# Attention products spread over a step's six score units, their turn moved to the step's end, and the turned maxima moved into the second scores' banks

## The chip, the core and the metric

The kernel runs on one core of one Trainium2 chip. The metric is the device time of one execution, in microseconds; three runs of the kernel before gave 324.05, 320.26 and 324.3 us, median 324.05 us. One execution was profiled. The engines are named as in the profile: PE (TensorE), DVE (VectorE), ACT (ScalarE), POOL (GpSimd) and SP (SyncE, which here only issues transfers).

## What is computed

Four sequences (B) of 512 tokens (T) and 256 features (D) go through layer norm; causal attention with 16 heads of 16 features and a feed-forward block in eight-bit precision both read the normed rows, and both are added to the input.

```python
xn = _layernorm(x)                        # x: (4, 512, 256)
q, k, v = proj(Wq), proj(Wk), proj(Wv)    # 16 heads of 16, q and k rotated
att = jnp.einsum('bhqd,bhkd->bhqk', q, k) / math.sqrt(hd)
att = jax.nn.softmax(att + mask, axis=-1)               # causal mask
out = jnp.einsum('bhqk,bhkd->bhqd', att, v)
x = x + out.transpose(0, 2, 1, 3).reshape(B, T, D) @ Wo.T + ffn(xn)
```

## The kernel before

Until about 158 us the kernel norms the rows, projects q, k and v, and runs the feed-forward block. From there to the end it runs the attention in 16 steps (STEPS): four sequences, four groups of four heads each (n // G is the sequence, n % G the group). This attention phase is what the change touches.

Scores are computed twice. The first scores (s1, line 946) are laid out with the queries on the partitions, so that DVE can reduce a row's maximum (reduce_max, line 708). The negated maxima are split in two parts on POOL (split_max, lines 442 and 444), turned on PE by a transpose (turn_max, line 972), copied by ACT into m_t (turned_max, line 575), and sent by SP (store_max, line 318) as extra rows into q_st. The second scores (s2, line 1083) have the keys on the partitions; with those extra rows the maximum is already subtracted, and ACT takes the exponential straight out of PSUM into probs (line 592). POOL clears the masked part (select, line 433). The attention products (pv, line 1114) multiply probs with v; one extra column of ones gives the denominators. DVE turns the products (turn_pv, line 818) and inverts the denominators (line 820), POOL divides (normalise, line 451), every second step DVE turns two groups back (turn_back, line 841), and ACT and POOL split that into a high and a low part (attn_hi, line 580; attn_lo, line 459). Once a sequence is done, PE projects it with Wo (project_pair, line 1122), DVE adds it to res (add_attention, line 852) and SP stores it.

The work is software-pipelined over the steps. In PE's loop pass n the six units u of PAIRS (two with query tile 3, two with tile 2, one each with tiles 1 and 0) each issue the first scores of step n + 3 and the second scores of step n + 1, interleaved; between the units stand the attention products of step n and the turned maxima of step n + 2. This document calls the six units of a pass S0 to S5, the attention products by query tile pv3 to pv0 (512, 384, 256 and 128 columns wide), and the maximum reductions of the units r0 to r5. Even and odd steps differ in turn_back, attn_hi and attn_lo, which run when n is even.

PSUM has eight banks. The first scores use two buffers of two banks, pair_x and pair_y, in turns. The order of these turns is the list pair_order: buffer k of the list is pair k % 2, and nobody may fill it before the entry two places earlier has been read (s_free). Besides the six units of a step the list also holds the turned maxima and the two halves of a Wo projection (y). The second scores go round three further banks (S2_BANK), freed by the exponentials; the eighth bank holds the attention products.

The order on each engine is written out by hand in its loop over n and u. In the kernel before, PE runs pv3 after S0, pv2 and then the turned maximum after S1, pv1 and pv0 after S2, and nothing after S3, S4 and S5; both halves of a Wo projection stand in one step (n % 4 = 1), behind S2 and S3. DVE turns the products between r4 and r5, and turns back behind r1. ACT copies attn_hi behind the exponentials of S3. SP waits, pass by pass, for the second scores of a step (the stacks q_st and k_st of the group are then free), loads the next sequence's stacks there (lines 307 and 309), and then waits for the turned maximum. PE waits for both transfers at the head of a pass.

## Time and profile before

| what | before |
|---|---|
| median of three runs | 324.05 us (320.26 to 324.3) |
| the profiled execution | 323.45 us, of which the span is 321.6 us |
| PE, DVE, ACT, POOL busy, share of the span | 80%, 77%, 56%, 37% |
| mean granted TensorE clock | 0.904 of 2.4 GHz |
| a usual attention step | 8.62 us |
| a step with the Wo projection of a sequence | 12.03 us |

The busy shares are means over the whole span, and the matmul ends behind PE's share are modelled. In the attention phase PE and DVE are both busy most of the time, and neither all of it; so the rows below are read by step: which engine waits, at which unit, and for whom. Step starts are taken as the start of the first second-score matmul of S0.

### The profile page before, as it was taken

The numbers are of one execution on the slowest core, as the hardware profiler recorded it, in microseconds if no ns is written. First come the engines' busy times: TensorE is split into PE (matmuls) and PEld (weight loads), VectorE is DVE, ScalarE is ACT, GpSimd is POOL, SyncE is SP. The second block draws the span as 40 slices with busy tenths as digits, with TensorE's granted clock in tenths as the row PEclk, the third lists the DMA queues.
The fourth block names the chain that finished last, engine by engine and source line by source line (L and its number), as shares of the span: only waits on it lengthen the run. The fifth ranks groups of instructions, "written<-read, shape, count | busy, mean of one in ns | idle before, by whom it ended". The sixth has DMA issues, their size and how long they took to land.

```text
span 321.6 us, 5657 instructions
## 1 busy us (share of the span) xinstructions
PE 257.5 (80%) x2072; PEld 155.8 (48%) x2080; DVE 246.1 (77%) x379; ACT 179.0 (56%) x333; POOL 118.4 (37%) x185
## 2 busy tenths in 40 slices
PE   0564587799779779967789889899888998889983
PEld 0452365477457547634453344445444464444543
DVE  2999879879959988799865688786878758885315
ACT  2777619528715953430365567574676636777541
POOL 4744743114214311120022445434364513646350
PEclk9956969989979999995857799899999899999979
DMA  6950000154996515400005656534754317500101
GB/s 222 394 172 2 1 8 0 20 192 182 178 193 194 204 36 191 183 3 2 3 11 97 194 166 182 174 93 86 164 101 100 86 19 167 102 4 4 66 2 65
DMA packets 21395, 34.30 MB, mean 107 GB/s; under 512 B 1772, under 2 KB 8556, under 8 KB 21368
## 3 DMA queue, kind: packets, MB, share of 16 engines
q1 hardware_dynamic: 21368, 33.94, 37.8%
q8 instruction: 17, 0.28, 0.4%
q14 instruction: 10, 0.08, 0.1%
HBM read 18.94 MB, written 14.68 MB: 105 GB/s over the span
## 4 chain that ended last, share of the span: by engine, by line
PE 48%; DVE 33%; ACT 8%; issue 7%; POOL 1%; DMA 1%; DVEq 0%; SPq 0%; ACTq 0%; POOLq 0%
PE pair_u L1114 12%; DVE m_neg L708 9%; PE pair_g L1083 8%; ACT probs L592 5%; PE pair_u L1083 4%; PE pair_x L913 4%; DVE big L735 3%; DVE prod L728 3%; PE pair_x L1122 3%; DVE summed L741 3%; PE pair_x L981 2%; DVE hl L756 2%; PE pair_y L946 2%; PE pair_x L946 2%; PE pair_y L981 2%
## 5 line engine op out<-in xcount | busy, mean ns | idle before, releaser
L592 ACT ACTIVATE probs<-pair_g 128x512 f32<-128x512 f32 (+2 forms) x128 | 63.1, 532 | 29.4 <-PE pair_g L1083 28.8
L433 POOL TENSOR_SCALAR_AFFINE_SELECT probs<-probs 128x512 f32<-128x512 f32 x64 | 40.6, 635 | 95.2 <-ACT probs L592 95.2
L708 DVE TENSOR_REDUCE m_neg<-pair_y 128x2 f32<-128x768 f32 (+3 forms) x48 | 49.5, 1031 | 17.9 <-PE pair_y L933 17.7
L1083 PE MATMUL pair_g<-q_st,k_st 50*128 50x512 f32 (+3 forms) x160 | 51.9, 392 | 13.9 <-DVE m_neg L708 10.0
L708 DVE TENSOR_REDUCE m_neg<-pair_x 128x2 f32<-128x1024 f32 (+3 forms) x45 | 46.7, 1037 | 9.9 <-PE pair_x L933 9.6
L405 POOL TENSOR_TENSOR qk<-rot 128x512 f32<-128x512 f32 x16 | 23.6, 1473 | 77.2 <-DVE rot L682 77.2
L1114 PE MATMUL pair_u<-probs,v_st 128*32 128x128 f32 (+3 forms) x512 | 49.5, 488 | 0.1
L592 ACT ACTIVATE probs<-pair_u 128x512 f32<-128x512 f32 x64 | 33.5, 523 | 20.2 <-PE pair_u L1083 17.7
L1083 PEld LDWEIGHTS pair_g<-q_st,k_st 50*128 50x128 f32 x160 | 26.9, 196 | 29.1 <-issue 12.3
L946 PE MATMUL pair_y<-k_st,q_st 48*128 48x384 f32 (+3 forms) x128 | 36.8, 389 | 3.1 <-DVE hl L756 2.1
L946 PE MATMUL pair_x<-k_st,q_st 48*128 48x128 f32 (+3 forms) x122 | 33.5, 388 | 0.8 <-DVE m_neg L708 0.8
L1083 PE MATMUL pair_u<-q_st,k_st 50*128 50x512 f32 (+2 forms) x96 | 29.8, 364 | 2.2 <-ACT probs L592 2.2
L513 ACT COPY v_all<-pair_x 128x256 f32<-128x256 f32 x16 | 5.9, 368 | 40.1 <-PE pair_x L914 40.1
L913 PE MATMUL pair_x<-w_qkv_h,xn_t_h 128*128 128x512 f32 x32 | 16.2, 505 | 14.4 <-DVE xn_t_l L628 9.3
L1083 PEld LDWEIGHTS pair_u<-q_st,k_st 50*128 50x128 f32 x96 | 16.4, 197 | 19.6 <-DVE m_neg L708 7.8
L946 PEld LDWEIGHTS pair_y<-k_st,q_st 48*128 48x128 f32 x128 | 19.0, 199 | 3.8 <-DVE hl L756 2.3
L995 PE MATMUL pair_g<-xn_t,w_gu 128*128 128x512 bf16 x56 | 16.1, 397 | 5.8 <-DVE w_gu L665 5.4
L946 PEld LDWEIGHTS pair_x<-k_st,q_st 48*128 48x128 f32 x122 | 17.9, 202 | 2.0 <-DVE m_neg L708 1.2
L519 ACT ACTIVATE gate<-pair_g 128x1024 bf16<-128x1024 f32 x16 | 16.4, 1026 | 4.0 <-PE pair_g L995 4.0
L818 DVE STREAM_TRANSPOSE pv_t<-pair_u 128x512 f32<-128x512 f32 (+1 forms) x17 | 11.4, 673 | 8.0 <-PE pair_u L1114 8.0
L1114 PEld LDWEIGHTS pair_u<-probs,v_st 128*32 128x32 f32 x512 | 12.6, 113 | 9.8 <-issue 2.5
L995 PE MATMUL pair_u<-xn_t,w_gu 128*128 128x512 bf16 x64 | 17.3, 395 | 0.0
(134 smaller groups left out, 587.8 us busy)
## 6 DMA issues: line engine op xcount, KB each, us to landing
q_scr<-hl SPq DMA_DIRECT2D x24, 256.0 KB
k_scr<-hl SPq DMA_DIRECT2D x24, 256.0 KB
q_st<-q_scr SPq DMA_DIRECT2D x32, 192.0 KB, 4.5
k_st<-k_scr SPq DMA_DIRECT2D x32, 192.0 KB, 4.9
res<-L_attn_x SPq DMA_DIRECT2D x4, 512.0 KB, 3.5
out<-res SPq DMA_DIRECT2D x3, 512.0 KB, 3.4
w_raw_gu<-L_ffn_w_gating SPq DMA_DIRECT2D x2, 512.0 KB, 5.4
w_raw_gu<-L_ffn_w_gating SPq DMA_DIRECT2D x1, 1024.0 KB, 8.6
```

Source lines behind the costliest of these rows:

```text
L405: pool.tensor_tensor(qk[k % 2][:], rot1[k % 2][:], rot2[k % 2][:], ALU.add).then_inc(s_qk, 1)
L433: pool.affine_select(diag, diag, [[0, HG], [1, P]], ALU.is_ge, 0.0, base=0, channel_multiplier=-1).then_inc(s_sel, 1)
L519: act.activation(gate[k % 2][:], pair_g[:], ACT.Gelu_apprx_tanh).then_inc(s_gel, 1)
L592: act.activation(probs[(n + 1) % 2][tile][:, 2 * o + p:2 * o + p + nh, :], bank[S2_BANK[v % 3]][:, 0:nh * w].rearrange("p (h q) -> p h q", ...
L708: dve.tensor_reduce(heads, scores, AX.X, ALU.max, negate=True).then_inc(s_free[b], 1)
L818: dve.transpose(turned, bank[PV_BANK][:, tokens]).then_inc(s_pvt, 1)
L913: pe.matmul(bank[0][:], tokens, w_qkv[b][:, c, 0:2 * D], **flags)
L946: pe.matmul(pair[buffer("s1", n, u)][:, o, hh * w:(hh + 1) * w], q_st[g][part, p + hh, tile * P:(tile + 1) * P], k_st[g][part, p + hh, 0:w ...
L981: last = pe.matmul(bank[banks[k]][:, 0:D], act8[:, m, k * P:(k + 1) * P], w_dn8[:, m, :], start=(m == 0), stop=(m == FM - 1))
L995: done = pe.matmul(pair[:, o, :], w_gu8[:, w, c, m * P:(m + 1) * P], xn_t8[:, c, :], start=(c == 0), stop=(c == C - 1))
L1083: done = pe.matmul(bank[S2_BANK[v % 3]][:, hh * w:(hh + 1) * w], k_st[g][part, p + hh, j * P:(j + 1) * P], q_st[g][part, p + hh, j * P:T], ...
L1114: last = pe.matmul(bank[PV_BANK][32 * h:32 * h + 32, j * P:T], v_st[n % 2][:, j, h, :], probs[n % 2][tile][:, h, :], start=(j == 0), stop= ...
```

## The change

Nothing that is computed changes; the same instructions run in another order and partly in other banks.

- The attention products are spread: pv3 behind S1, pv2 behind S2, pv1 behind S4, pv0 behind S5. DVE turns them behind r5 (it was behind r4).
- The turned maxima leave pair_order. From step 1 on they take turns in the three banks of the second scores: the new list small_order has 13 entries a step, two per unit and the maximum behind S1, and entry k waits for the reader of entry k - 3 (an exponential, or ACT's copy of a maximum). The semaphores s_mt and s_mte stand for "turned" and "copied".
- pair_order so alternates pair_x and pair_y over the six units alone, except where a Wo half takes a turn.
- The two halves of a Wo projection move to the ends of two successive steps (n % 4 = 1 and 2), each behind pv0, and DVE adds each there. attn_t has two copies. SP stores the sequence two passes later.
- DVE turns back behind r3 (was r1); ACT runs attn_hi behind the exponentials of S5 (was S3); POOL divides at the head of its pass (was behind the third select) and runs attn_lo at its end.

```diff
         for n in range(-1, STEPS):
             for u in range(NP):
                 if n + 3 < STEPS:
                     pair_order.append(("s1", n + 3, u))
-                if u in (2, 3) and n > G and n % G == 1:
-                    pair_order.append(("y", n // G - 1, u - 2))
-                if u == 1 and n + 2 < STEPS:
-                    pair_order.append(("max", n + 2, 0))
+            if n > G and n % G in (1, 2):
+                pair_order.append(("y", n // G - 1, n % G - 1))
...
+        small_order = []
+        for n in range(STEPS):
+            for u in range(NP):
+                small_order += [(n, u, 0), (n, u, 1)]
+                if u == 1 and n + 1 < STEPS:
+                    small_order.append(("max", n + 1))
...
+            return bank[S2_BANK[small_place[key] % 3]]
...
@@ SP
-                if i > 0 and g == 1:
+                if i > 0 and g == G - 1:
                     store_y(i - 1)
@@ POOL
+                if n >= 1:
+                    normalise(n - 1)
+                if n + 1 < STEPS:
                     for tile, exps in TILE_EXPS[:3]:
                         select(n + 1, tile, exps)
-                if n > 0 and n % 2 == 0:
-                    attn_lo((n - 2) // G, (n - 2) % G // 2)
-                if 0 <= n < STEPS - 1:
-                    normalise(n)
                 if n + 3 < STEPS:
                     split_max(n + 3)
                 if n + 1 < STEPS:
                     select(n + 1, *TILE_EXPS[3])
+                if n > 0 and n % 2 == 0:
+                    attn_lo((n - 2) // G, (n - 2) % G // 2)
@@ ACT
-                    if u == 3 and n > 0 and n % 2 == 0:
+                    if u == NP - 1 and n > 0 and n % 2 == 0:
                         attn_hi((n - 2) // G, (n - 2) % G // 2)
@@ DVE
-                    if u == 1 and n > 0 and n % 2 == 0:
+                    if u == 3 and n > 0 and n % 2 == 0:
                         turn_back((n - 2) // G, (n - 2) % G // 2)
-                    if u in (2, 3) and n > G and n % G == 1:
-                        add_attention(n // G - 1, u - 2)
-                    if u == 4 and 0 <= n < STEPS - 1:
-                        turn_pv(n)
+                if 0 <= n < STEPS - 1:
+                    turn_pv(n)
+                if n > G and n % G in (1, 2):
+                    add_attention(n // G - 1, n % G - 1)
@@ PE
+            def small_room(*key):
+                at = small_place[key]
+                if at >= 3:
+                    earlier = small_order[at - 3]
+                    if earlier[0] == "max":
+                        pe.wait_ge(s_mte, earlier[1])
+                    else:
+                        pe.wait_ge(s_exp, NX * earlier[0] + 2 * earlier[1] + earlier[2] + 1)
...
-                        for tile in {0: (3,), 1: (2,), 2: (1, 0)}.get(u, ()):
+                        for tile in {1: (3,), 2: (2,), 4: (1,), 5: (0,)}.get(u, ()):
                             pv(n, tile)
-                    if u in (2, 3) and n > G and g == 1:
-                        pe.wait_ge(s_atl, C * i)
-                        project_pair(i - 1, u - 2)
                     if u == 1 and n + 2 < STEPS:
                         turn_max(n + 2)
+                if n > G and g in (1, 2):
+                    project_pair(i - 1, g - 1)
```

What this does to PE's order around the turned maximum and S2. Before, from pv2 (probs_2) over the turned maximum, which is written into pair_y, and the eight matmuls of S2, to pv1 and pv0:

```order
L1114 MATMUL pair_u<-probs_2,v_st 32x384 x4
L972 MATMUL pair_y<-ident,m_parts 32x128
L1083 MATMUL pair_g<-q_st,k_st 128x384
L946 MATMUL pair_x<-k_st,q_st 128x384
L1083 MATMUL pair_u<-q_st,k_st 128x384
L946 MATMUL pair_x<-k_st,q_st 128x384
L931 MATMUL pair_x<-mask_b,pick_b 128x128
L933 MATMUL pair_x<-mask_b,pick_b 128x64
L931 MATMUL pair_x<-mask_b,pick_b 128x128
L933 MATMUL pair_x<-mask_b,pick_b 128x64
L1114 MATMUL pair_u<-probs_1,v_st 32x256 x4
L1114 MATMUL pair_u<-probs_0,v_st 32x128 x4
```

The same place after the change, from pv3 (probs_3) over the turned maximum, now in a bank of the second scores, and S2, to pv2:

```order
L1146 MATMUL pair_u<-probs_3,v_st 32x512 x4
L1011 MATMUL pair_u<-ident,m_parts 32x128
L1115 MATMUL pair_g<-q_st,k_st 128x384
L971 MATMUL pair_x<-k_st,q_st 128x384
L1115 MATMUL pair_g<-q_st,k_st 128x384
L971 MATMUL pair_x<-k_st,q_st 128x384
L956 MATMUL pair_x<-mask_b,pick_b 128x128
L958 MATMUL pair_x<-mask_b,pick_b 128x64
L956 MATMUL pair_x<-mask_b,pick_b 128x128
L958 MATMUL pair_x<-mask_b,pick_b 128x64
L1146 MATMUL pair_u<-probs_2,v_st 32x384 x4
```

S2 now takes the pair buffer that S0 used, not the one that S1 used, and one block of products instead of two stands behind it. DVE's order in an even step before, from r1 to r5 (L708 are the reductions, L841 the turn back, L818 and L820 the turn of the products and the inverse denominators):

```order
L708 TENSOR_REDUCE m_neg1<-pair_x 128x2
L841 STREAM_TRANSPOSE attn<-divided 128x512
L708 TENSOR_REDUCE m_neg1<-pair_x 128x2
L708 TENSOR_REDUCE m_neg1<-pair_y 128x2
L708 TENSOR_REDUCE m_neg1<-pair_x 128x4
L818 STREAM_TRANSPOSE pv_t0<-pair_u 128x512
L820 RECIPROCAL denom0<-pv_t0 128x16
L708 TENSOR_REDUCE m_neg1<-pair_y 128x4
```

And an even step after, from r1 to the inverse denominators:

```order
L732 TENSOR_REDUCE m_neg1<-pair_y 128x2
L732 TENSOR_REDUCE m_neg1<-pair_x 128x2
L732 TENSOR_REDUCE m_neg1<-pair_y 128x2
L865 STREAM_TRANSPOSE attn<-divided 128x512
L732 TENSOR_REDUCE m_neg1<-pair_x 128x4
L732 TENSOR_REDUCE m_neg1<-pair_y 128x4
L842 STREAM_TRANSPOSE pv_t0<-pair_u 128x512
L844 RECIPROCAL denom0<-pv_t0 128x16
```

The reductions now read pair_x and pair_y strictly in turns; the turn back stands behind r3 and the turn of the products behind r5.

## Rows read from the trace of the kernel before

**Rows 1.** Busy time by stretch: four single attention steps, then the last ones.
```profile
core 0: us, PE busy (x) PEld busy (x) DVE busy (x) ACT busy (x) POOL busy (x), PEclk, DMA share, GB/s
188.70:197.33 8.63, 7.82 (x89) 3.90 (x90) 7.53 (x10) 6.06 (x14) 3.53 (x8) 1.00 0.61 192
197.33:205.95 8.62, 7.59 (x91) 3.84 (x91) 6.92 (x9) 5.88 (x14) 5.28 (x10) 1.00 0.61 183
205.95:215.83 9.88, 9.36 (x89) 4.22 (x90) 7.52 (x10) 6.06 (x14) 3.54 (x8) 0.83 0.47 135
...
215.83:227.86 12.03, 10.83 (x113) 6.88 (x114) 8.26 (x11) 5.96 (x14) 5.29 (x10) 1.00 0.41 86
...
292.56:302.30 9.74, 8.98 (x76) 5.59 (x74) 3.68 (x7) 5.73 (x15) 4.98 (x10) 1.00 0.01 3
302.30:309.04 6.74, 5.90 (x48) 2.80 (x49) 1.68 (x3) 5.75 (x14) 3.34 (x6) 1.00 0.23 78
```

**Rows 2.** Timeline of PE, the odd step from 197.33: start, us, [idle before <-releaser].
```profile
197.33 0.46 PE L1083 MATMUL pair_g<-q_st,k_st 50*128 50x512 f32 x1 [0.21 <-ACT probs L592]
...
198.10 1.06 PE L1114 MATMUL pair_u<-probs,v_st 128*32 128x512 f32 x8
199.09 0.50 PE L1083 MATMUL pair_u<-q_st,k_st 50*128 50x512 f32 x1
...
199.87 0.85 PE L1114 MATMUL pair_u<-probs,v_st 128*32 128x384 f32 x8
200.65 0.28 PE L972 MATMUL pair_x<-ident,m_parts 128*32 128x128 f32 x1
201.27 0.44 PE L1083 MATMUL pair_g<-q_st,k_st 50*128 50x384 f32 x1 [0.33 <-DVE m_neg L708]
...
201.92 0.86 PE L1114 MATMUL pair_u<-probs,v_st 128*32 128x256 f32 x16
...
204.49 0.32 PE L1083 MATMUL pair_g<-q_st,k_st 50*128 50x128 f32 x1
...
205.95 0.47 PE L1083 MATMUL pair_g<-q_st,k_st 50*128 50x512 f32 x1 [0.62 <-DVE m_neg L708]
```

**Rows 3.** Timeline of DVE, the same step, from r2 to r5.
```profile
202.04 0.96 DVE L708 TENSOR_REDUCE m_neg<-pair_y 128x2 f32<-128x768 f32 x1 [0.82 <-PE pair_y L933]
203.47 0.96 DVE L708 TENSOR_REDUCE m_neg<-pair_x 128x2 f32<-128x768 f32 x1 [0.47 <-PE pair_x L933]
204.46 1.23 DVE L708 TENSOR_REDUCE m_neg<-pair_y 128x4 f32<-128x1024 f32 x1
205.60 0.71 DVE L818 STREAM_TRANSPOSE pv_t<-pair_u 128x512 f32<-128x512 f32 x1
206.51 0.63 DVE L708 TENSOR_REDUCE m_neg<-pair_x 128x4 f32<-128x512 f32 x1
```

**Rows 4.** Busy time by stretch: three low spells, and the stretch ahead of the second.
```profile
179.60:183.10 3.50, 3.50 (x20) 0.93 (x24) 1.83 (x3) 1.72 (x4) 1.81 (x5) 0.51 0.80 259
...
203.40:206.80 3.40, 2.71 (x38) 1.73 (x40) 3.26 (x5) 2.57 (x7) 1.39 (x3) 1.00 0.51 130
206.80:210.20 3.40, 3.40 (x20) 0.95 (x24) 1.81 (x3) 1.71 (x4) 1.81 (x5) 0.53 0.78 240
...
254.60:258.10 3.50, 3.50 (x20) 0.92 (x23) 1.93 (x3) 1.79 (x4) 2.54 (x6) 0.52 0.99 200
```

**Rows 5.** Timeline of SP: a pass's first load; then k_st's loads, issue to landing.
```profile
205.18 0.55 SPq L307 DMA_DIRECT2D q_st<-q_scr  x1
...
207.67 2.04 SPq L309 DMA_DIRECT2D k_st<-k_scr  x1
...
DMA to landing us min/median/max: 3.7/4.8/5.8
```

**Rows 6.** Timeline of PE before the first step: S2 behind its turned maximum.
```profile
162.76 0.69 PE L1083 MATMUL pair_g<-q_st,k_st 50*128 50x384 f32 x1 [1.01 <-DVE m_neg L708]
```

**Rows 7.** Chain that ended last: the last step's attention products.
```profile
309.11 4.03 PE pair_u L1114 x32
```

More of the change, by code:

```diff
@@ L141, in build @@
             attn = sb("attn", [P, T], at=pb)
-            attn_t = [sb(f"attn_t_{part}", [P, C, T], F32R, at=pb) for part in "hl"]
+            attn_t = [[sb(f"attn_t{n}_{part}", [P, C, T], F32R, at=pb) for part in "hl"] for n in range(2)]
             pv_t = [sb(f"pv_t{n}", [P, T], at=pb) for n in range(2)]
@@ L314, in store_max @@
                 g = n % G
-                sp.wait_ge(s_free[buffer("max", n, 0)], earlier("max", n, 0) + 1)
+                if n == 0:
+                    sp.wait_ge(s_free[buffer("max", 0, 0)], earlier("max", 0, 0) + 1)
+                else:
+                    sp.wait_ge(s_mte, n)
                 for a in range(2):
@@ L572, in turned_max @@
             def turned_max(n):
-                b = buffer("max", n, 0)
-                act.wait_ge(s_pair, filled("max", n, 0))
-                act.copy(m_t[:], pair[b][0:2 * HG * TT, 0, 0:P]).then_inc(s_free[b], 1)
+                if n == 0:
+                    b = buffer("max", 0, 0)
+                    act.wait_ge(s_pair, filled("max", 0, 0))
+                    act.copy(m_t[:], pair[b][0:2 * HG * TT, 0, 0:P]).then_inc(s_free[b], 1)
+                else:
+                    act.wait_ge(s_mt, n)
+                    act.copy(m_t[:], small_bank("max", n)[0:2 * HG * TT, 0:P]).then_inc(s_mte, 1)
             def attn_hi(i, c, tokens=slice(0, T)):
+                if c == 0 and i >= 2:
+                    act.wait_ge(s_pair, filled("y", i - 2, 1))
                 act.wait_ge(s_atn, C * i + c + 1 + (tokens.start > 0))
-                act.copy(attn_t[0][:, c, tokens], attn[:, tokens]).then_inc(s_ate, 1)
+                act.copy(attn_t[i % 2][0][:, c, tokens], attn[:, tokens]).then_inc(s_ate, 1)
             turned_max(0)
@@ L965, in s1 @@
                 s1_masks(n, u)
+            def small_room(*key):
[4 more added lines that the diff above has]
+                        pe.wait_ge(s_mte, earlier[1])
+                    else:
+                        pe.wait_ge(s_exp, NX * earlier[0] + 2 * earlier[1] + earlier[2] + 1)
             def turn_max(n):
-                b, at = buffer("max", n, 0), earlier("max", n, 0)
                 pe.wait_ge(s_m, n + 1)
-                if at:
-                    pe.wait_ge(s_free[b], at)
-                pe.transpose(pair[b][0:2 * HG * TT, 0, 0:P],
-                             m_parts[n % 2][:].bitcast(F32).rearrange("p a h t -> p (a h t)"),
-                             ident[:]).then_inc(s_pair, 1)
+                if n == 0:
+                    b, s_done = buffer("max", 0, 0), s_pair
+                    pe.wait_ge(s_free[b], earlier("max", 0, 0))
+                    turned = pair[b][0:2 * HG * TT, 0, 0:P]
+                else:
+                    small_room("max", n)
+                    turned, s_done = small_bank("max", n)[0:2 * HG * TT, 0:P], s_mt
+                pe.transpose(turned, m_parts[n % 2][:].bitcast(F32).rearrange("p a h t -> p (a h t)"),
+                             ident[:]).then_inc(s_done, 1)
             def down(i, k, banks=DOWN_BANK):
@@ L1117, in pv, with project @@
                     last.then_inc(s_pv, 1)
-            def project(dst, t, c, first, last):
+            def project(dst, i, t, c, first, last):
                 for n, (a, b) in enumerate(PARTS):
-                    done = pe.matmul(dst, attn_t[a][:, c, t * P:(t + 1) * P], w_o[b][:, c, :], start=(first and n == 0),
-                                     stop=(last and n == C), skip_group_check=True)
+                    done = pe.matmul(dst, attn_t[i % 2][a][:, c, t * P:(t + 1) * P], w_o[b][:, c, :],
+                                     start=(first and n == 0), stop=(last and n == C), skip_group_check=True)
                 return done
@@ L1155, in _ @@
             for t in range(TT):
-                project(pair[b][:, t // 2, D * (t % 2):D * (t % 2) + D], t, 0, t % 2 == 0, False)
+                project(pair[b][:, t // 2, D * (t % 2):D * (t % 2) + D], B - 1, t, 0, t % 2 == 0, False)
             for t in range(TT):
@@ L1159, in _ @@
                     pe.wait_ge(s_atl_end, t // 2 + 1)
-                done = project(pair[b][:, t // 2, D * (t % 2):D * (t % 2) + D], t, 1, False, True)
+                done = project(pair[b][:, t // 2, D * (t % 2):D * (t % 2) + D], B - 1, t, 1, False, True)
                 if t % 2:
```

34 lines of the change are left out of this document (19 added, 15 removed).

## Prediction

> **What bounds the kernel now.** I read the busy time by step first, then PE's timeline of one odd step with the waits in brackets, then DVE's timeline of the same step. The steps are alike: 8.62 us in the odd step from 197.33, 8.63 in the even one before it [rows 1]. Neither engine fills that time: DVE is busy 6.92 us in the odd step and 7.53 in the even one. PE's busy share has modelled ends, so I add its work from start to start [rows 2]: S0 0.77, pv3 0.99, S1 0.78, pv2 0.78, the turned maximum 0.28, S2 0.65, pv1 and pv0 together 0.78 (as many columns as pv2), S3 and S4 the rest of 2.57 until S5 starts, 1.79, less at most 0.24 (S5 starts 0.06 after r3 ends at 204.43, so it waited for r3 [rows 3]), S5 1.46 less the 0.62 in brackets, 0.84. The sum is 7.66, or 7.42 without S5's wait; I take 7.4.
>
> So a step is neither PE's sum nor DVE's but a hand-over in which each waits for the other, at three places. S2 waits 0.33 for r1, because the turned maximum stands between S1 and S2 in the turns of the pair buffers and S2 gets S1's buffer [rows 2]; then DVE, done with r1, waits 0.82 until S2 is filled [rows 3]. r3 comes 0.47 late, because pv1 and pv0, 0.78 us, stand between S2 and S3 [rows 2, 3]. And the next step's S0 waits 0.62 for DVE, since S3, S4 and S5 follow each other with no products between them while the turn of the products, 0.71, stands between r4 and r5 [rows 2, 3].
>
> **A usual step after the change.** Put S0 at 0 and use the same pieces. S1 0.77, pv3 1.55, turned maximum 2.54, S2 2.82, pv2 3.47, S3 4.25, S4 4.8, pv1 5.8, S5 6.3, pv0 7.1, next S0 7.4. I split 0.78 of pv1 and pv0 by their 256 and 128 columns into 0.52 and 0.26. A reduction can start about 0.85 after its unit's start, as now (202.04 against 201.27, 0.77) [rows 2, 3]. DVE then has: r5 of the step before until about 0.4, the turn until 1.1, the inverse until 1.3, r0 until 2.5, r1 3.7, r2 4.5, r3 6.0, r4 7.2. Every release is ahead of its use: S1 needs r5 (0.4 against 0.77), pv3 the turn (1.1 against 1.55), S2 now r0 (2.5 against 2.82), S3 r1 (3.7 against 4.25), S4 r2 (4.5 against 4.8), S5 r3 (6.0 against 6.3), next S0 r4 (7.2 against 7.4). The odd step is PE's own 7.4. In even steps the turn back, a transpose of the form of the products' turn, 0.71 [rows 3], now stands between r3 and r4, so r4 ends at about 7.75 and S0 waits for it: 7.75. What r5 and the turn lose there is back by S2.
>
> ACT, 5.9 to 6.1 us a step [rows 1], stays below both, and the third bank's turns hold: the exponential three places back ends at least 0.05 us before each second score in this walk, tightest at S4. The copy of the maximum is PE's wait for nobody, since entry k + 3 after it is S3's first score 1.1 us later. attn_hi moves from between the exponentials of S3 and S4 to behind those of S5, where it delays the next S0's exponentials by about 0.2 and no bank. POOL has 3.5 to 5.3 us of work in a step [rows 1]: with division ahead of the selects it divides about 2 us into the pass, and the turn back reads at 6. These moves I cost at nothing; were POOL's cover gone, the turn back would hold r4 and so S0.
>
> Steps 0 to 12 are usual steps, 6 odd and 7 even: 6 x (8.62 - 7.4) + 7 x (8.63 - 7.75) = 13.5 us less. The margins are a tenth or two, and I expect small losses in some: 0.1 a step, 1.3 back.
>
> **Wo.** A step with both halves takes 12.03 against 8.62 [rows 1], so 3.4 for two halves, PE's own products. After it each half stands at a step's end behind pv0. DVE then waits about 0.8 for the half, adds (some 0.7, as long as the turn), and r0 follows as S0 fills; S1, which needs the half's buffer, comes 0.77 behind S0. So 1.65 to 1.75 twice: no gain, no loss.
>
> **Transfers.** SP starts a pass's loads when the second scores are through, 0.77 before the next S0 (205.18 against 205.95), and in the busiest pass the last load, issued at 207.67, landed up to 5.8 us later, 8.3 after the first issue [rows 5]. S0 after the change comes about 0.15 sooner behind the last second scores, so this lands near 7.7 of a 7.4 us step: I put 0.5 us for that one pass and nothing for the others, where 1.75 of issuing and 4.8 of landing end near 6.0.
>
> **The clock.** In 203.4 to 206.8 PE ran at 2.4 GHz, 2.71 of 3.40 us busy with scores and no attention product; from 206.8 it was granted 0.53, the 1.2 GHz level, for 3.4 us [rows 4]. That step took 9.88, so a fall costs 1.25 us [rows 1]. Three usual steps have such a spell, at 179.6, 206.8 and 254.6 [rows 4]. After the change no stretch of PE longer than S0 and S1 (1.55 us) or S3 and S4 is without products, so I take two of the three away: 2.5 us. Bounds: nothing to 3.8. The Trainium skill (TensorE: Matmul & The Clock Gate, section "Why this matters for your kernels") ties a fall in the middle of a kernel to a long idle gap of the engine; here PE never waited longer than 0.62 us in the step before the fall, so by that rule the falls are not this schedule's doing and would stay: the sum would be 2.5 us higher. The row speaks against it as the cause here.
>
> **The two ends.** Before step 0 S2 waits 1.01 for a reduction because of the turned maximum [rows 6]; S2 now needs an earlier one: 1.0 less. Steps 13 and 14 take 9.74 and 6.74 [rows 1], the first with both Wo halves (3.3). With a half each, PE's pieces without first scores and with 1.7 of Wo come to about 7.4 a step: 1.6 less over both. The last products took 4.03 [rows 7] against 2.55 at 2.4 GHz (0.99 + 0.78 + 0.78), because the clock fell at 309; I take half of 1.5 back, 0.7. Before the attention phase nothing changes.
>
> **The sum**, against the profiled execution's own 323.45 (span 321.6 and 1.85 around it): -13.5 + 1.3 + 0.5 - 2.5 - 1.0 - 1.6 - 0.7 = -17.5, so 305.95, about 306. That execution stands 0.2% under the median, 324.05, so I let the number stand. A measurement of this kernel can tell about 2% from no change: under 317.6 counts as faster.
>
> **Rivals.**
> 1. The transfers set the step. If loads take their longest, 1.75 + 5.8 after an issue 0.6 ahead of S0 in passes that now stall none, every step with loads has a floor near 7.0; each 1 us that SP is stalled in issue lifts it by as much, to 8.0. The 12 passes that load would then gain 0.6 instead of 1.04: 311. For it: one load stalled SP 2.04 us in issue [rows 5]. Against it: median landing 4.8. Chance 0.13.
> 2. The turn at the step's end becomes the new wait. The products now end last, and r5, turn, inverse and r0 stand in a row ahead of S2 with 0.3 of margin. If r5 starts later than about 0.4 into the step, r0 is late for S2, and as S2's buffer is r0's, each of 13 steps loses what r0 is late. At 0.6 us a step, 8 us of the gain are gone: 314, and with the falls staying, 317. For it: DVE is at 7.5 of 7.75 in even steps. Against it: r0 would have to slip by twice its margin in odd steps as well. Chance 0.15.
> 3. The change doesn't do what it says: PE's own pieces are longer when they stand close (7.7 rather than 7.4, the upper end of the first part), so that odd steps gain 0.9 and even steps 0.8: 13 x 0.85 = 11, and 309. This I hold within the range of the likeliest.
>    The three falls of the clock may also all stay, since they came at S0 behind a wait of 0.62 that even steps keep in part: 308.5, 0.2 of the likeliest's chance. That is the rule of the Trainium skill's page "TensorE: Matmul & The Clock Gate" named above, worked out here.
> 4. Slower: the low clock becomes the usual state of the phase. The products are what PE did ahead of steps that kept 2.4 GHz; thinned out over the step they might keep it nowhere. The price is 1.25 a fall; with two falls in each of 13 steps 32 us come on top of a sum without the clock's term, 308.5 less the 3.8 that are there now: 337. It decides from about 14 falls, one a step, on. For it: PE fell without a long wait. Against it: in the Wo step, denser, the clock stayed at 1.00 [rows 1]. Chance 0.04.
>
> **How the numbers follow.** The likeliest has 0.68, with its own range 301 (all falls gone, margins hold) to 310. Rivals 1 and 2 reach to 317. I give 300 to 316, which leaves out rival 4, the worse half of rival 2 and a better case than my walk. Faster by over 2%: all of the likeliest, nearly all of rival 1, two thirds of rival 2, together 0.90, less 0.07 for what I have not seen: 0.83. Within 2%: 0.12, the rest of rival 2 and most of the unseen; slower: rival 4 and a little, 0.05.
>
> **What would show it.** Odd steps near 7.4 and even ones near 7.75 between two S0 starts; no bracket before S2 in PE's timeline, and r2 and r3 without 0.82 and 0.47 ahead of them; in even steps a wait of S0 for r4 of about 0.4. The clock at 1.00 in all steps but one. It would be wrong if S2 or S0 waited for DVE in odd steps too (rival 2), if PE waited for a transfer at a pass's head (rival 1), or if PEclk stood below 0.9 through the phase (rival 4).

## Result, and the profile after

The kernel after takes 304.67 us (median of four runs, 304.44 to 306.7) against 323.56 us before (four runs, 320.26 to 324.3): a ratio of 0.948, 95% interval 0.942 to 0.954, 5% faster. Medians here count all runs; ratios and intervals count only a kernel's fast runs, since some executions of the same kernel take over 1.5% longer than its fastest. The profiled execution took 304.87 us with a span of 303.1, so 18.5 us of span are gone. Busy time of the kernel after by stretch: usual steps (even, odd, even), the two steps with half a Wo projection each, steps 13 and 14, and everything from 171.4 on.

```profile
core 0: us, PE busy (x) PEld busy (x) DVE busy (x) ACT busy (x) POOL busy (x), PEclk, DMA share, GB/s
183.14:191.23 8.09, 7.74 (x93) 3.75 (x90) 7.44 (x10) 6.09 (x14) 3.85 (x8) 1.00 0.66 206
191.23:198.89 7.66, 7.66 (x89) 3.75 (x89) 6.80 (x9) 5.82 (x14) 5.04 (x9) 1.00 0.69 199
198.89:206.99 8.10, 7.75 (x94) 3.76 (x90) 7.44 (x10) 6.09 (x15) 3.85 (x8) 1.00 0.56 173
206.99:216.28 9.29, 9.29 (x101) 5.22 (x101) 8.13 (x11) 5.82 (x14) 6.00 (x12) 1.00 0.55 119
216.28:225.79 9.51, 9.38 (x103) 5.25 (x103) 8.17 (x10) 6.21 (x14) 3.78 (x9) 1.00 0.47 91
275.77:284.12 8.35, 7.62 (x67) 3.95 (x63) 2.57 (x6) 6.21 (x14) 6.20 (x12) 1.00 0.02 4
284.12:292.24 8.12, 7.39 (x62) 3.85 (x61) 2.28 (x4) 5.95 (x13) 3.48 (x6) 1.00 0.00 0
171.40:303.10 131.70, 123.60 (x1349) 64.65 (x1345) 102.24 (x131) 86.77 (x197) 64.58 (x121) 1.00 0.43 109
```

Against [rows 1], an odd step fell from 8.62 to about 7.68 (7.66 to 7.70) and an even one from 8.63 to 8.10. In the odd step none of PE's matmuls waits for DVE any more; by the view it is busy for all of its 7.66 us, but matmul ends are modelled, and short waits for ACT hide in that, as the weight loads below show. From 171.4 to the end the clock is 1.00; none of the falls of [rows 4] is left.

The odd step on PE, against [rows 2]; then those of its weight loads that wait; then DVE's r2 and r3, against [rows 3]:

```profile
191.23 0.47 PE L1115 MATMUL pair_g<-q_st,k_st 50*128 50x512 f32 x1 [0.32 <-DVE m_neg L732]
...
192.92 1.06 PE L1146 MATMUL pair_u<-probs,v_st 128*32 128x512 f32 x8
193.91 0.28 PE L1011 MATMUL pair_u<-ident,m_parts 128*32 128x128 f32 x1
194.13 0.44 PE L1115 MATMUL pair_g<-q_st,k_st 50*128 50x384 f32 x1
...
197.19 0.64 PE L1146 MATMUL pair_u<-probs,v_st 128*32 128x256 f32 x8
...
198.54 0.43 PE L1146 MATMUL pair_u<-probs,v_st 128*32 128x128 f32 x8
198.89 0.50 PE L1115 MATMUL pair_u<-q_st,k_st 50*128 50x512 f32 x1
```

```profile
192.38 0.18 PEld L1115 LDWEIGHTS pair_g<-q_st,k_st 50*128 50x128 f32 x1 [0.31 <-ACT probs L616]
196.57 0.18 PEld L1115 LDWEIGHTS pair_u<-q_st,k_st 50*128 50x128 f32 x1 [0.19 <-ACT probs L616]
197.76 0.18 PEld L1115 LDWEIGHTS pair_g<-q_st,k_st 50*128 50x128 f32 x1 [0.41 <-DVE m_neg L732]
```

```profile
194.89 0.96 DVE L732 TENSOR_REDUCE m_neg<-pair_x 128x2 f32<-128x768 f32 x1 [0.21 <-PE pair_x L958]
196.33 0.96 DVE L732 TENSOR_REDUCE m_neg<-pair_y 128x2 f32<-128x768 f32 x1 [0.47 <-PE pair_y L958]
```

S2 at 194.13 has no bracket any more, and S0 at 198.89 has none. S0 at 191.23, which ends the even step, still waits 0.32 for r4. DVE's wait ahead of r2 fell from 0.82 to 0.21; the 0.47 ahead of r3 is unchanged, but it is now idle time of an engine that bounds nothing in an odd step. Inside S1 PE now waits for an exponential (192.38); its wait for one inside S4 (196.57) was there before the change too, 0.19 at 203.72. The 0.41 at 197.76 lies beside pv1 and costs nothing.

The last products, against [rows 7], take 2.29 us (they start at 292.24 and the next row on PE at 294.53) instead of 4.0:

```profile
292.24 2.36 PE L1146 MATMUL pair_u<-probs,v_st 128*32 128x512 f32 x32
```

### The profile page after: what moved, and what is told of

Read it like the earlier page. It is cut to its first block, busy times and chain, and to the rows that moved or that the text cites. A ratio compares the mean times of both kernels' runs of the same rounds, so it can differ in the third digit from the quotient of the medians.

```text
span 303.1 us, 5666 instructions
## 1 busy us (share of the span) xinstructions
PE 248.4 (82%) x2080; PEld 148.7 (49%) x2080; DVE 245.7 (81%) x379; ACT 178.6 (59%) x333; POOL 119.3 (39%) x185
## 4 chain that ended last, share of the span: by engine, by line
PE 55%; DVE 30%; issue 8%; ACT 4%; POOL 1%; DMA 1%; DVEq 0%; SPq 0%; ACTq 0%; POOLq 0%
PE pair_u L1146 13%; PE pair_g L1115 10%; PE pair_u L1115 4%; DVE m_neg L732 4%; PE pair_x L938 4%; DVE prod L752 3%; DVE big L759 3%; PE pair_y L971 3%; DVE summed L765 3%; DVE hl L780 2%; PE pair_x L971 2%; PE pair_x L1019 2%; PE pair_x L1154 2%; DVE rot L703 2%; PE pair_y L1019 2%
## 5 line engine op out<-in xcount | busy, mean ns | idle before, releaser
L732 DVE TENSOR_REDUCE m_neg<-pair_x 128x2 f32<-128x768 f32 (+3 forms) x47 | 51.1, 1086 | 7.9 <-PE pair_x L958 6.8
L1115 PE MATMUL pair_g<-q_st,k_st 50*128 50x128 f32 (+3 forms) x170 | 52.9, 384 | 4.8 <-ACT probs L616 2.3
L732 DVE TENSOR_REDUCE m_neg<-pair_y 128x2 f32<-128x1024 f32 (+3 forms) x46 | 45.2, 982 | 8.8 <-PE pair_y L958 7.6
L1146 PE MATMUL pair_u<-probs,v_st 128*32 128x128 f32 (+3 forms) x512 | 48.0, 452 | 0.0
L616 ACT ACTIVATE probs<-pair_u 128x512 f32<-128x512 f32 (+1 forms) x64 | 33.8, 528 | 10.5 <-PE pair_u L1115 9.9
L971 PE MATMUL pair_y<-k_st,q_st 48*128 48x128 f32 (+3 forms) x124 | 34.7, 381 | 3.3 <-DVE hl L780 2.1
L971 PE MATMUL pair_x<-k_st,q_st 48*128 48x256 f32 (+3 forms) x126 | 35.9, 390 | 0.8 <-DVE m_neg L732 0.8
L1115 PE MATMUL pair_u<-q_st,k_st 50*128 50x512 f32 (+3 forms) x86 | 28.8, 376 | 0.5 <-ACT probs L616 0.5
L971 PEld LDWEIGHTS pair_y<-k_st,q_st 48*128 48x128 f32 x124 | 18.5, 196 | 4.0 <-DVE hl L780 2.3
L1115 PEld LDWEIGHTS pair_u<-q_st,k_st 50*128 50x128 f32 x86 | 14.9, 193 | 9.5 <-issue 4.0
L971 PEld LDWEIGHTS pair_x<-k_st,q_st 48*128 48x128 f32 x126 | 18.5, 196 | 2.0 <-DVE m_neg L732 1.0
L539 ACT CAST up<-pair_u 128x1024 bf16<-128x1024 f32 x16 | 16.2, 1010 | 0.0
```

The lines of the kernel that those rows point to most:

```text
L539: act.copy(up[k % 2][:], pair_u[:]).then_inc(s_upc, 1)
L616: act.activation(probs[(n + 1) % 2][tile][:, 2 * o + p:2 * o + p + nh, :], small_bank(n + 1, u, o)[:, 0:nh * w].rearrange("p (h q) -> p h ...
L732: dve.tensor_reduce(heads, scores, AX.X, ALU.max, negate=True).then_inc(s_free[b], 1)
L971: pe.matmul(pair[buffer("s1", n, u)][:, o, hh * w:(hh + 1) * w], q_st[g][part, p + hh, tile * P:(tile + 1) * P], k_st[g][part, p + hh, 0:w ...
L1115: done = pe.matmul(small_bank(n, u, o)[:, hh * w:(hh + 1) * w], k_st[g][part, p + hh, j * P:(j + 1) * P], q_st[g][part, p + hh, j * P:T], ...
L1146: last = pe.matmul(bank[PV_BANK][32 * h:32 * h + 32, j * P:T], v_st[n % 2][:, j, h, :], probs[n % 2][tile][:, h, :], start=(j == 0), stop= ...
```

## Experiments

A profiled execution differs from another by up to 2.2 us before the attention phase, where the work of all these kernels is the same: pass -1 started between 156.04 and 158.23 us in all these profiles. So the table gives beside the median the phase alone, from S0 of pass -1 to the end of the span, in the profiled execution. Low spells are those that begin after step 0.

| kernel | median us | phase us | odd, even step | low spells |
|---|---|---|---|---|
| before | 321.86 to 324.57 | 163.65 | 8.62, 8.63 | 4 |
| after; again | 304.67; 305.75 | 146.8; 146.4 | 7.68, 8.10 | 0; 0 |
| maxima only | 318.73 | 157.5 | 8.24, 8.22 | 3 |
| spread only | 312.16 | 154.3 | 8.06 to 8.40, 8.79 | 0 |
| Wo in one step | 307.37 | 147.6 | 7.68, 8.09 | 0 |
| turn back behind r2; again | 305.02; 305.50 | 145.6; 146.7 | 7.70, 7.70 | 1; 0 |
| and S1's score last; again | 304.85; 303.04 | 144.6; 145.4 | 7.59, 7.60 | 0; 1 |
| turn back, pv0 behind S3 | 304.55 | 146.0 | 7.82, 7.83 | 0 |
| turn back, pv1 behind S5 | 306.48 | 146.1 | 7.71, 7.74 | 0 |
| after, all products behind S2 | 335.67 (one) | 175.7 | 8.65 to 9.12 without a fall | 10 |

The two single spells begin at 298 and 299 us, under the last Wo projection, and cost 0.7 and 0.2 there (its twelve products 2.43 and 2.01 us instead of 1.71).

**Each half of the change alone.** In the first kernel only the banks of the turned maxima are those of the kernel after; in the second all but these. The waits and semaphores that follow from it are not shown.

```diff
 # maxima only: the kernel before, and
-                if u == 1 and n + 2 < STEPS:
-                    pair_order.append(("max", n + 2, 0))
+                if u == 1 and n + 1 < STEPS:
+                    small_order.append(("max", n + 1))
 # spread only: the kernel after, with the two pair_order lines back
```

> The kernel before with one part of the change: the turned maxima take turns in the three banks of the second scores; products, turn of the products, turn back and both Wo halves stay where they were. Theory (two parts, each frees another hand-over): S2 no longer waits 0.33 us for r1, so some 0.3 to 0.4 us a step, 13 steps, and 1.0 in pass -1 are gained, but S3, S4, S5 and the next S0 still follow each other without products, so S0's wait for r4 (0.62) and r3's 0.47 stay: usual steps near 8.25, 316 to 319 us. Theory of the clock (a long stretch of PE without attention products lets the clock fall): low spells inside the phase stay, two to four of them, mean clock near 0.90. Rival one (the maxima's bank alone makes the gain): 305 to 308 us. Rival two (the maxima make none of it): 322 to 324.

> The kernel after with the turned maxima put back into the turns of the pair buffers; products spread over the units, turn of the products at the end, Wo halves in two steps stay. Theory: S2 takes S1's buffer again and waits for r1, which ends some 0.4 to 0.65 us behind the maximum; 13 steps lose that, and pass -1 loses 1.0: 310 to 314 us, steps of 8.1 to 8.4. No fall of the clock inside steps 1 to 12, since the products are spread: granted clock 1.00 from the first step on. Rival one (the spread alone makes the gain): 304 to 306. Rival two (clock falls are chance): one to three low spells also here.

Maxima only: 318.73 us, 0.985 of before (0.980 to 0.990). Busy time of an odd step, and of two of its three low spells:

```profile
194.31:202.57 8.26, 7.53 (x89) 3.83 (x90) 6.95 (x9) 5.88 (x14) 5.29 (x10) 1.00 0.65 194
185.20:188.60 3.40, 3.40 (x22) 0.96 (x19) 1.64 (x2) 1.42 (x3) 1.93 (x5) 0.50 0.76 214
239.80:243.20 3.40, 3.40 (x20) 0.87 (x16) 1.74 (x3) 1.64 (x4) 1.69 (x5) 0.50 0.77 173
```

The step loses 0.38, about what S2 had waited; S0's wait for r4 is still there (0.65 at 202.57), and so are falls of the clock. Spread only: 312.16 us, 0.974 of before (0.970 to 0.977). PE's waits at S2 in one even step and at the next S0, then DVE's wait for S2:

```profile
188.15 0.44 PE L1088 MATMUL pair_g<-q_st,k_st 50*128 50x384 f32 x1 [0.63 <-DVE m_neg L712]
...
193.31 0.47 PE L1088 MATMUL pair_g<-q_st,k_st 50*128 50x512 f32 x1 [0.32 <-DVE m_neg L712]
```

```profile
188.92 0.96 DVE L712 TENSOR_REDUCE m_neg<-pair_x 128x2 f32<-128x768 f32 x1 [0.83 <-PE pair_x L938]
```

S2 waits for r1 again, now 0.63, since the turn of the products has made r1 later; an even step is even slower than before (8.79 against 8.63). So in a step the halves need each other: the spread moves the turn ahead of r0, and only the maxima's new banks allow S2 to run on r0 and not on r1. Of the phase's 16.9 us the maxima alone bring 6.2, the spread alone 9.4, and 1.3 come only with both (most of the clock's part is in the spread's share; the maxima alone had one spell fewer than before). Both times came within the forecast of the hand-over theory, though the even step of the spread alone lies above its 8.1 to 8.4; the rivals by which one half makes all of it are out.

**Wo halves in one step again.** PE's part of the edit; the turns, the additions and the store follow it.

```diff
-                if n > G and g in (1, 2):
-                    project_pair(i - 1, g - 1)
+                if n > G and g == 1:
+                    project_pair(i - 1, 0)
+                    project_pair(i - 1, 1)
```

> The kernel after with both Wo halves again in one step (behind pv0 of the step with n % 4 = 1, one after the other), their two additions behind the turn of the products. Theory (Wo is PE's own products and costs the same in one place as in two): the step with both takes 7.7 + 2.9 to 3.2, the even one after it 8.1; 304.5 to 306 us, no difference that can be told. Rival (the split is a part of the gain, because two additions in a row hold the next step's S0 and S1): 306.5 to 308, S0 or S1 waiting 0.7 us or more for an addition.

The step with both takes 10.74 and the one behind it 8.09, together 18.83; apart they take 9.29 and 9.51, together 18.80. So the split is worth nothing in a step. It is worth 0.8 us once, at the end (steps 13 and 14 take 17.29 instead of 16.47): with both halves in step 13, the last products have nothing ahead of them and wait for the turn of the products before; in the kernel after, the second half covers that wait. PE in this kernel:

```profile
294.94 2.36 PE L1147 MATMUL pair_u<-probs,v_st 128*32 128x512 f32 x32 [0.93 <-DVE pv_t L842]
```

The median, 307.37 (304.87 to 309.36), lies where the rival put it, but not by the rival's mechanism: no addition holds a step. This wait is 0.8 of it, and its profile began pass -1 later than most, at 158.18.

**The turn back behind r2.** One line on DVE, in the kernel after:

```diff
-                    if u == 3 and n > 0 and n % 2 == 0:
+                    if u == 2 and n > 0 and n % 2 == 0:
                         turn_back((n - 2) // G, (n - 2) % G // 2)
```

> The kernel after with the turn back of even steps moved from behind r3 to behind r2, where DVE waits 0.48 us for S3. Theory (even steps are 0.4 longer than odd ones because the turn back holds r4 and so the next S0): S0's wait of 0.32 for r4 goes, even steps 7.75 instead of 8.10, six or seven of them: 302 to 303 us. Rival (even steps are longer for PE's or ACT's own work, attn_hi in front of the next exponentials): 304.5 to 305, even steps stay at 8.0 or more. Second rival (r3 comes late instead and holds S5): 304.5 to 306, S5 waiting for m_neg.

Even and odd step of this kernel, then DVE in an even step:

```profile
184.19:191.88 7.69, 7.66 (x93) 3.70 (x89) 7.41 (x10) 5.69 (x14) 3.84 (x8) 1.00 0.68 215
191.88:199.59 7.71, 7.68 (x95) 3.71 (x91) 6.92 (x9) 6.21 (x15) 5.03 (x9) 1.00 0.68 206
```

```profile
203.29 0.96 DVE L732 TENSOR_REDUCE m_neg<-pair_x 128x2 f32<-128x768 f32 x1
204.16 0.70 DVE L865 STREAM_TRANSPOSE attn<-divided 128x512 f32<-128x512 f32 x1
204.79 0.92 DVE L732 TENSOR_REDUCE m_neg<-pair_y 128x2 f32<-128x768 f32 x1
205.71 1.23 DVE L732 TENSOR_REDUCE m_neg<-pair_x 128x4 f32<-128x1024 f32 x1
```

The turn now fills DVE's 0.48 of waiting for S3, r3 follows at once, and an even step is as long as an odd one. The theory held for the step, 0.40 less, but that counts in three steps only: those with Wo gain 0.19, and step 12 was at 7.71 already, since the S0 behind it has no first scores and needs no r4. Steps 1 to 13 are 1.4 us shorter, not the 2.1 or more of six or seven steps. The total does not show it: 305.02 and 305.50 us.

**PE's waits for the exponentials.** Three edits on top of the last kernel: S1's second score of the upper half behind S1's first scores and masks; pv0 behind S3 and pv1 behind S5; pv1 behind S5 with pv0. The masks' part of the first is not shown; in the second the closing flag and the semaphore go with pv1, now last.

```diff
+                if more and s2s and u in (1,):
+                    small_room(n + 1, u, 0)
+                    for hh in range(PAIRS[u][2]):
+                        s2_half(n + 1, u, 0, hh)
+                        s1_half(n + 3, u, 1, hh)
+                    for hh in range(PAIRS[u][2]):
+                        s1_half(n + 3, u, 0, hh)
+                    s1_masks(n + 3, u, (1, 0))
+                    small_room(n + 1, u, 1)
+                    for hh in range(PAIRS[u][2]):
+                        s2_half(n + 1, u, 1, hh)
+                    return
```

```diff
-    {1: (3,), 2: (2,), 4: (1,), 5: (0,)}
+    {1: (3,), 2: (2,), 3: (0,), 5: (1,)}
+    {1: (3,), 2: (2,), 5: (1, 0)}
```

> The kernel with the turn back behind r2, and in unit S1 the second score of the upper half (o = 1), which waits some 0.31 us for the exponential of S0's first score to give its bank back, is moved behind both first scores and the masks of S1. Theory (odd steps were 7.68 and not 7.4 because of PE's waits for ACT in S1 and S4): S1 1.05 becomes 0.75 to 0.85, steps 7.70 become 7.45 to 7.5, 13 steps: 3 us less than with the turn back alone, profiled phase from step 1 to the products of step 15 shorter by 2.5 to 3.3; 301 to 303 us. Rival (the wait is not PE's bound, DVE with 7.42 busy of 7.70 in even steps is next): odd steps 7.45, even steps stay 7.65 or more, S0 or S2 waiting for m_neg: 303 to 304. Second rival (reordering costs PE the side-by-side run of two half-height scores): S1 stays at 1.0, no gain.

> The kernel with the turn back behind r2, and the two small products exchanged and moved: pv0 behind S3, pv1 behind S5 (before: pv1 behind S4, pv0 behind S5). S4's 0.19 us of waiting for the exponential then lies behind pv0. Theory (PE's waits for ACT are what is left): S4 1.08 becomes 0.9, steps 7.70 become 7.5: 2 to 2.5 us less over the steps, 302 to 303.5. Rival (S5, now without a product ahead of it, waits for r3 instead; it was ready only some 0.1 to 0.2 us before its turn): steps stay at 7.65 to 7.8, S5 waiting for m_neg.

> The kernel with the turn back behind r2, and pv1 moved from behind S4 to behind S5, so that pv1 and pv0 stand together as before the change, and S3, S4, S5 follow each other for some 2.4 us. What it tells apart: why PE's pieces came to 7.68 a step. If standing apart is what lengthens the products (0.57 + 0.35 against 0.78 together), steps of 7.70 become 7.55 to 7.6. If a wait for the exponentials only moves when a product is moved (as when pv0 went behind S3: S4 shorter by 0.30, S5 longer by 0.18), S5 gets a wait of 0.2 to 0.4 for an exponential or for r3 and steps stay at 7.7 to 7.9. Clock: scores alone for 2.4 us and then 1.7 us, parted by 0.85 us of products; by the theory of the clock (the stretch of 3.4 us ahead of the falls before the change, 4 to 5 us where all products stand behind S2) none or one spell of 0.5 in the steps.

With the score last, PE's S1 from its start to pv3:

```profile
191.10 0.48 PE L1115 MATMUL pair_g<-q_st,k_st 50*128 50x512 f32 x1
191.10 0.71 PE L971 MATMUL pair_y<-k_st,q_st 48*128 48x512 f32 x2
...
191.60 0.49 PE L1115 MATMUL pair_g<-q_st,k_st 50*128 50x512 f32 x1
...
192.03 1.06 PE L1158 MATMUL pair_u<-probs,v_st 128*32 128x512 f32 x8
```

The wait for ACT is gone from S1, yet S1 takes 0.93 and not the 0.75 to 0.85 forecast (1.05 before). By the timeline the moved score, 191.60, has no first score to run beside it any more (in the kernel after, 192.38 and 192.39 start together); no run tests this reading apart. 0.10 a step is left, in both kinds of step, a half or less of what was expected. With pv0 behind S3, S4 falls from 1.08 to 0.78, but S5 grows from 0.78 to 0.96 (its second half now starts 0.25 behind the first, 198.15 and 198.40), and the next S0 comes 0.72 behind pv1's start instead of 0.57; the step is 7.82, longer than without the edit. With pv1 and pv0 together the step is 7.71 to 7.74: S4 still waits 0.18 and S5 0.31 to 0.33 for r3. So putting the two together shortens no step. Moving a product moves the wait to the next unit, as the other theory in both expectations had it, though in the first of these two edits that wait is for an exponential (198.40) and not for r3.

**The clock.** All four products behind S2, in the kernel after:

```diff
-    {1: (3,), 2: (2,), 4: (1,), 5: (0,)}
+    {2: (3, 2, 1, 0)}
```

> The kernel after with all four products of a step behind S2, so that S3, S4, S5 and the next S0 and S1 follow each other with no product between them, some 4 us and more of scores alone; all else (maxima in the three banks, turn of the products at the end, Wo halves) as in the kernel after. Theory of the clock (a long stretch without products lets the clock fall to 0.5): spells of 3.4 us come back inside the steps, at least as many as the three before the change, PEclk visibly under 1.00 in several steps. Rival (the falls before the change came from PE's waits of 0.3 and 0.6 at S2 and S0, or by chance): none, or one. Time: DVE waits for S3 some 2.6 us, hand-over again, steps of 8.3 to 9: 312 to 320 us without falls, 1.25 us more for each fall.

The stretch ahead of a low spell, four low spells, and a step without one:

```profile
176.70:180.10 3.40, 2.47 (x27) 1.26 (x25) 3.37 (x6) 2.57 (x7) 2.40 (x6) 1.00 0.76 192
180.10:183.50 3.40, 3.33 (x20) 1.29 (x24) 2.10 (x3) 1.24 (x4) 0.80 (x2) 0.50 0.76 128
190.30:193.70 3.40, 3.40 (x20) 1.27 (x24) 2.01 (x2) 1.14 (x4) 0.71 (x2) 0.50 0.71 113
200.60:207.40 6.80, 6.48 (x46) 2.71 (x48) 2.35 (x3) 1.70 (x6) 2.23 (x4) 0.50 0.53 127
296.10:299.50 3.40, 3.29 (x20) 1.29 (x24) 2.14 (x3) 1.28 (x4) 0.84 (x2) 0.51 0.02 5
210.00:219.10 9.10, 7.57 (x89) 4.15 (x90) 7.22 (x10) 5.98 (x14) 3.83 (x8) 1.00 0.48 97
```

With the same work, the same banks and the same turn, nine spells come in the steps instead of none; a tenth begins at 330 us, when the last Wo projection is through. The time, 335.67 us, lies above the forecast (312 to 320 and 1.25 a fall, so 323 to 331): most steps without a fall take 9.1, and two of the spells last 6.8 us. Transfers do not make the falls: in those at 296.1 and 306.4 the DMA engines are busy 2 and 4% of the time.

This kernel also waits more (S0 1.08 for r4 at 219.10), so alone it would not part the order from the waits. Two others do: the spread-only kernel waits 0.63 at S2 and 0.32 at S0 and has no fall from step 1 on, though the kernel before fell with 0.33 and 0.62; and the repeat of the turn back behind r2, below, waits 1.52 once with its clock at 1.00. So a wait alone does not make a fall here. The falls go with scores that run long without products between them. The longest stretch of PE without attention or Wo products is 3.95 us before the change (S3 to the next pv3) and 4.1 in the maxima-only kernel, 6.4 to 7.2 here; it is 2.0 in the kernel after and in the spread-only one, and 2.5 with pv1 behind S5, where none falls. Idle time of PE does not part the two: in the 3.4 us ahead of the third fall of the kernel before, at 254.8, PE waited nowhere longer than 0.22, while the spread-only kernel keeps 1.00 through a stretch with its 0.63 in it. These two rows, of the kernel before and of the spread-only one:

```profile
251.30:254.70 3.40, 2.92 (x36) 1.75 (x37) 3.33 (x5) 3.05 (x8) 1.95 (x3) 1.00 0.12 25
```

```profile
184.70:188.10 3.40, 2.79 (x25) 0.94 (x25) 3.36 (x5) 2.32 (x5) 2.57 (x6) 1.00 0.87 274
```

Two things stay open. Of steps 1 to 12 only three fell before the change, with the same order in all, and no run shows why those. And what in a product keeps the clock up was not tried.

**Repeats.** The kernel after and the two best variants once more.

> The kernel after, unchanged, beside the kernels below on the same chip, to have the time of each against it. Both theories: steps as before (7.7 odd, 8.1 even), 304 to 306 us, no spell of the low clock between step 1 and the last products. What it tells apart: whether the time ahead of pass -1 (156.3 to 158.2 us in the profiles so far) and the spells in it go with the kernel or with the execution; by the theory that they are of the execution, this profile may start pass -1 anywhere in that range.

> The kernel after with the turn back behind r2, once more, for its median beside the kernel after's 305.75 and its clock. By the steps it is 1.4 to 1.5 us shorter than the kernel after (five even steps by 0.40, two Wo steps by 0.19, two longer by 0.04); 303 to 305 us. Does a low spell at the tail (from the last products on, 0.7 us lost in its first profile) come again? If it goes with the kernel, the tail is 11.5 us again behind the start of the last step's products, if with the execution, 10.9.

> The kernel with the turn back behind r2 and the second score of S1's upper half moved to S1's end, once more: its six executions before were 302.1, 302.3, 302.5 and 307.2, 308.9, 309.4. If the long ones have falls of the clock inside the steps, this profile, should it fall on one, shows spells of 0.5 between step 1 and the last products, and the mean granted clock of each long execution stands 0.02 or more under that of the short ones; if all of it lies ahead of pass -1, the steps are 7.60 again in any case. Median 302 to 305 us.

The kernel after repeats its steps from 1 on to 0.02 us, with pass -1 at 157.51 and not 156.31: what lies ahead of the phase goes with the execution. The turn back behind r2 gave something new, one step of 9.29 us at a clock of 1.00. Its busy time, and all that PE's matmuls waited for a transfer in its attention phase:

```profile
183.97:193.26 9.29, 7.74 (x93) 3.75 (x90) 8.75 (x12) 6.21 (x14) 4.76 (x11) 1.00 0.69 207
```

```profile
PE pair_g L1115 <- DMA q_st<-m_t: 1.5, 1, 1.5
...
PE pair_g L1115 <- DMA k_st<-k_scr: 0.2, 1, 0.2
```

PE waited 1.5 us at the head of a pass for the turned maximum's rows or a load behind SP's stalled issues (one of 1.97 us), and 0.2 behind step 4. The repeat of the S1 variant waits 0.6 at the same place (8.30 instead of 7.59). In the kernel after no matmul waits so in either profile. At 7.6 to 7.7 us a step the transfers are the bound of single passes, in some executions and not in others. That variant, 303.04 us (301.52 to 305.27) beside 305.50 for the turn back alone on the same chip, has the lowest median here: its phase is 1.0 to 2.2 us shorter than that of the kernel after. Its earlier six runs, 302.11 to 309.43 us, scatter too much for the totals to prove it. Of the 2.8 us between its two profiles 2.1 lie ahead of pass -1, and neither has a spell in the steps.

## Why the prediction was right, and where not

The forecast was 306.0 us, range 300 to 316, and the median came at 304.67; against the span of the profiled execution:

| term | predicted | measured |
|---|---|---|
| hand-over, steps 0 to 12 | -13.5 + 1.3 = -12.2 | -9.5 |
| clock in the steps | -2.5 | -3.8 |
| Wo, two sequences in steps 0 to 12 | 0 | -0.8 |
| transfers | +0.5 | 0 |
| pass -1 | -1.0 | -1.1 |
| steps 13 and 14 | -1.6 | 0.0 |
| last products | -0.7 | -1.7 |
| ahead of the phase | 0 | -1.6 |
| sum | -17.5 | -18.5 |

Steps 0 to 12 took 124.44 us before (168.12 to 292.56) and take 110.37 (165.40 to 275.77). Of the 14.1, the clock is what the three steps with a spell took beyond their like (1.34, 1.26 and 1.20), Wo what a sequence's two steps took beyond theirs (3.4 and 3.0), and the hand-over the rest. The sum is right partly because errors cancel.

**Right.** The three waits of the hand-over were the right places, and two of them went as walked: S2 has no bracket, S0 none in odd steps. The even step is longer for the reason given, the turn back ahead of r4 (0.32 of wait against a forecast of 0.35), which its move to behind r2 showed. Pass -1 gave its 1.0 [rows 6]. The falls of the clock are the schedule's doing, as [rows 4] suggested: with the products spread none is left in the steps, with all of them behind S2 nine come. The Trainium skill (TensorE: Matmul & The Clock Gate, section "Why this matters for your kernels") ties a fall in the middle of a kernel to a long idle gap of the engine. The trace does not agree with it here: between step 1 and the last products no wait of PE is longer than 0.66 us in the kernel before and 1.09 in the one with all products behind S2.

**Wrong in size.** The usual step: 7.68 and 8.10, not 7.4 and 7.75. One of the signs did not come either: r3's 0.47 did not go, since S3 still stands behind pv2, but it bounds nothing now. The term that was too large is the hand-over's 13.5, and what failed in it is the sentence that the exponential three places back ends at least 0.05 us before each second score, tightest at S4. It is late at two units. At S1 by 0.31, which is new: S0 and S1 together take 1.69, not the 1.55 of [rows 2], where pv3 stood between them and gave ACT its time. At S4 by 0.19, which the trace of the kernel before has as well:

```profile
203.72 0.18 PEld L1083 LDWEIGHTS pair_g<-q_st,k_st 50*128 50x128 f32 x1 [0.19 <-ACT probs L592]
```

So that wait was within the pieces of the sum, unseen, and lengthens no step against it. The other large part is pv1 and pv0, 0.92 apart against 0.78 together; as pv1's move showed, bringing them together gains nothing, since the next unit then waits. S3 and S4 take 1.63 against 1.55, the turned maximum 0.22 against 0.28. The forecast's 0.1 a step for lost margins was for DVE and not for this, and rival 3 (pieces of 7.7) named the size without the cause.

**The clock** was sized at two falls of three in usual steps (the one at 254.6 lies in a Wo step); all three went, and the one under the last products as well, which makes that term 1.7 and not 0.7.

**Wo** was put at no gain. A pair of halves before cost 3.4 (12.03 less 8.62 [rows 1]), not all of it PE's own products as the text had it: the second half also waited for DVE's addition.

```profile
223.80 0.36 PE L1122 MATMUL pair_x<-w_o_h,attn_t_h 128*128 128x256 f32 x1 [0.22 <-DVE res L852]
```

The step that failed is reading 3.4 as PE's. After the change a pair costs 3.0: that wait is gone, and the half of the even step fills the time in which S0 would wait for r4. With the turn back behind r2, where S0 has no such wait, a pair costs 3.25 (9.33 and 9.32 less twice 7.70). DVE's wait for a half was 0.37 and 0.28 where 0.8 was expected.

**Steps 13 and 14** gained nothing, 16.48 before and 16.47 after, where 1.6 was expected. Without first scores PE waits for ACT there, and it did so before the change too. Before, in S5 of step 13 and in S4 and S5 of step 14:

```profile
301.72 0.43 PE L1083 MATMUL pair_u<-q_st,k_st 50*128 50x128 f32 x2 [0.51 <-ACT probs L592]
...
307.29 0.82 PE L1083 MATMUL pair_g<-q_st,k_st 50*128 50x256 f32 x4 [0.28 <-ACT probs L592]
308.67 0.44 PE L1083 MATMUL pair_u<-q_st,k_st 50*128 50x128 f32 x2 [0.57 <-ACT probs L592]
```

After, in S1 and S4 of step 13, and alike in step 14:

```profile
276.95 0.50 PE L1115 MATMUL pair_u<-q_st,k_st 50*128 50x512 f32 x1 [0.45 <-ACT probs L616]
...
280.77 0.50 PE L1115 MATMUL pair_g<-q_st,k_st 50*128 50x256 f32 x2 [0.28 <-ACT probs L616]
```

That is 1.36 over both steps before and 1.46 after. The sum of 7.4 a step counted PE's pieces and left these waits out; the change moved them and took none away.

**Ahead of the phase** nothing was changed, and still 1.6 us of this pair of profiles lie there, because the clock was low for one spell of 3.4 us between 38 and 70 us where the profile before has two, of 6.8 and 3.4; the repeat gave back 1.2 of it. A difference of two single profiles holds such a term whatever the change does.

**Rivals.** Transfers as the bound (rival 1) did not come true for the kernel after, where k_st's loads land within 5.6 us in the steps, much as in [rows 5]; it showed in single passes of the two faster variants. The turn at the step's end (rival 2) did not hold S2; it does as soon as S2 needs r1, as in the spread-only kernel. The usual low clock (rival 4) did not come; spreading the products did the opposite.

## What to carry to other kernels

Where two engines hand buffers to each other in turns, find for every fill which release it needs and what stands in front of that release on its engine; two edits that each move one of these can each bring only a part alone, and one of them may even lengthen a step. When a unit is moved away from between two others, look also at the third engine that used the time between them: here ACT lost the gap between S0 and S1. Before a sum of an engine's pieces is taken as its floor, look for the waits that are already inside them: here those for ACT at S4 and in the last steps. And keep the engine's dense work spread over a step rather than in one block, if the trace shows that the clock falls where that work is absent.

## What the runs showed of the hardware

The granted clock of TensorE depended on the order of the same instructions: with the products of a step in one block behind S2, it went to 0.50, the 1.2 GHz level, nine times in the steps; spread over four places it stayed at 1.00, the 2.4 GHz level, for 131.7 us. Ahead of the falls PE issued scores and their masks and was busy for 2.7 to 2.9 of 3.40 us before the change and about 2.5 of 3.40 in the row shown with all products behind S2. A wait of 1.52 us with the products spread brought no fall.

The other surprise is how little of a wait of 0.31 us a reordering gave back, 0.10. By the timeline two scores on different halves of the rows start together (192.38 and 192.39) and share their time, and stop doing so when they are parted; that this is the whole of the missing 0.2 is not shown.
